# Layer norm, linear attention and routed experts: chunk 0 in two halves, and the last ones of the value rows behind VectorE's normalisation of chunk 1

## The diff under test

Of chunk 0 each step from the statistics to the transposed rows in SBUF is done in two halves of two tiles each (one batch), with a semaphore count for each half; the first half's transposes go to the bank `kv_ps_t`, the second half's to the second half of `feat[2]`, and the q and k projections of chunk 0 are four matmuls of 256 columns in place of two of 512. The warm-up transposes behind the turn fall from four to two and stand between the two halves. All later counts on these semaphores go up by one (`CB - 1`). GpSimd waits for VectorE's normalisation of chunk 1 before it writes the ones of the last four batches.

```diff
         xnT_bank = [kv_ps_t[:, :], feat[2][:, 0:512]]
+        first_xnT_bank = [kv_ps_t[:, 0:S], feat[2][:, 512:512 + S]]
...
             ones_of_v(ONES[0], ONES[1])
-            pool.wait_ge(xn_dve, 1)
+            pool.wait_ge(xn_dve, CB)
             ones_of_v(ONES[1], ONES[2])
             normalise(1)
+            pool.wait_ge(xn_dve, CB + 1)
             ones_of_v(ONES[2], ONES[3]).then_inc(mask_ready, 1)
             then(pool.iota(rank_i[:, :, :], [[0, RT], [-1, E]], base=E, channel_multiplier=0))
...
+            def turn_first_rows(h):
+                pe.wait_ge(xn_dve, h + 1)
+                for n in range(K):
+                    ins = pe.transpose(first_xnT_bank[h][:, n * P:(n + 1) * P], rows_all[:, K * h + n, 0:D], ident[:, :])
+                ins.then_inc(xnT_ps, 1)
+
+            def project_first(w, bank, h):
+                pe.wait_ge(xnT_ready, h + 1)
+                return pe.matmul(bank[:, h * S:(h + 1) * S], w[:, :], xnT[0][:, h * S:(h + 1) * S], start=True, stop=True)
...
             keep_warm(20)
-            turn_rows(0)
-            keep_warm(4)
+            turn_first_rows(0)
+            keep_warm(2)
             pe.wait_ge(wqk_in, 16 * 2)
+            turn_first_rows(1)
+            project_first(wq_sb, q_bank[0], 0)
+            project_first(wk_sb, k_bank[0], 0)
+            project_first(wq_sb, q_bank[0], 1).then_inc(qk_ps, 1)
+            project_first(wk_sb, k_bank[0], 1).then_inc(qk_ps, 1)
             for c in range(CHUNKS):
-                if c < EARLY:
+                if 0 < c < EARLY:
...
+            def first_deviation(h):
+                act.wait_ge(mv_ready, h + 1)
+                t = slice(h * K, (h + 1) * K)
+                act.activation(std[:, t], meanvar[:, t, 1], ACT.Sqrt, bias=ln_eps[:, 0:1]).then_inc(std_ready, 1)
+
+            def save_first_xnT(h):
+                act.wait_ge(xnT_ps, h + 1)
+                act.activation(xnT[0][:, h * S:(h + 1) * S], first_xnT_bank[h], ACT.Copy).then_inc(xnT_ready, 1)
...
-            deviation(0)
-            save_xnT(0)
+            for h in range(CB):
+                first_deviation(h)
+            for h in range(CB):
+                save_first_xnT(h)
             deviation(1)
...
+            def first_means(h):
+                half_stats(0, h)
+                dve.wait_ge(stats_ready, h + 1)
+                for t in range(h * K, (h + 1) * K):
+                    ins = dve.bn_aggr(meanvar[:, t, :], stats[:, t, :])
+                ins.then_inc(mv_ready, 1)
+
+            def first_normalise(h):
+                dve.wait_ge(std_ready, h + 1)
+                ts = slice(h * K, (h + 1) * K)
+                dve.reciprocal(rstd[:, ts], std[:, ts]).then_inc(rstd_ready, 1)
+                dve.wait_ge(rstd_ready, h + 1)
+                for t in range(h * K, (h + 1) * K):
+                    ins = dve.tensor_scalar(rows_all[:, t, 0:D], x_all[:, 0, t * D:(t + 1) * D] if h == 0 else
+                                            x_all[:, 1, (t - K) * D:(t - K + 1) * D],
                                             meanvar[:, t, 0:1], rstd[:, t:t + 1], ALU.subtract, ALU.mult)
                 ins.then_inc(xn_dve, 1)
 
...
-            for c in range(CHUNKS):
+            for h in range(CB):
+                first_means(h)
+            for h in range(CB):
+                first_normalise(h)
+            for c in range(1, CHUNKS):
                 row_stats(c, 1 if c >= 3 else 0)
```

More of the change, by code:

```diff
@@ L419, in normalise @@
             def normalise(c):
-                pool.wait_ge(rstd_ready, c + 1)
+                pool.wait_ge(rstd_ready, CB + c)
                 for t in range(c * CT, c * CT + NORM[c]):
@@ L456, in move @@
                                         rows_all[:, t, :], None).then_inc(x_moved, 16)
-            pool.wait_ge(xn_dve, CHUNKS)
+            pool.wait_ge(xn_dve, CB + CHUNKS - 1)
             moved = [0]
@@ L495, in turn_rows @@
                 due(pe, xn_ready, c)
-                pe.wait_ge(xn_dve, c + 1)
-                due(pe, xnT_ready, c - 1)
+                pe.wait_ge(xn_dve, CB + c)
+                if c > 1:
+                    pe.wait_ge(xnT_ready, CB + c - 2)
                 for n in range(CT):
@@ L500, in turn_rows @@
                 ins.then_inc(xnT_ps, 1)
+            def turn_first_rows(h):
[6 more added lines that the diff above has]
+                return pe.matmul(bank[:, h * S:(h + 1) * S], w[:, :], xnT[0][:, h * S:(h + 1) * S], start=True, stop=True)
             def project_qk(c):
                 s = c % 2
-                pe.wait_ge(xnT_ready, c + 1)
+                pe.wait_ge(xnT_ready, CB + c)
                 due(pe, qk_saved, 2 * c - 2)
@@ L540, in project_late_q @@
             def project_late_q():
-                pe.wait_ge(xnT_ready, CHUNKS)
+                pe.wait_ge(xnT_ready, CB + CHUNKS - 1)
                 v_in(pe, CB * CHUNKS)
@@ L786, in _ @@
             act.activation(warm[:, :], ln_eps[:, :], ACT.Sqrt)
+            def first_deviation(h):
[5 more added lines that the diff above has]
+                act.activation(xnT[0][:, h * S:(h + 1) * S], first_xnT_bank[h], ACT.Copy).then_inc(xnT_ready, 1)
             def deviation(c):
-                act.wait_ge(mv_ready, c + 1)
+                act.wait_ge(mv_ready, CB + c)
                 t = slice(c * CT, (c + 1) * CT)
@@ L794, in save_xnT @@
             def save_xnT(c):
-                act.wait_ge(xnT_ps, c + 1)
+                act.wait_ge(xnT_ps, CB + c)
                 due(act, v_ps, 2 * c - 2)
@@ L949, in row_scale @@
             def row_scale(c):
-                dve.wait_ge(std_ready, c + 1)
+                dve.wait_ge(std_ready, CB + c)
                 t = slice(c * CT, (c + 1) * CT)
@@ L985, in normalise @@
             def normalise(c):
-                dve.wait_ge(rstd_ready, c + 1)
+                dve.wait_ge(rstd_ready, CB + c)
                 for t in range(c * CT + NORM[c], (c + 1) * CT):
                     ins = dve.tensor_scalar(rows_all[:, t, 0:D], x_all[:, t // K, (t % K) * D:(t % K + 1) * D],
+                                            meanvar[:, t, 0:1], rstd[:, t:t + 1], ALU.subtract, ALU.mult)
+                ins.then_inc(xn_dve, 1)
+            def first_means(h):
[12 more added lines that the diff above has]
+                                            x_all[:, 1, (t - K) * D:(t - K + 1) * D],
                                             meanvar[:, t, 0:1], rstd[:, t:t + 1], ALU.subtract, ALU.mult)
```

## What the kernel has to compute

```python
xn = _layernorm(x, axis=-1)
# attention: q, k, v = xn W + b, 16 heads of 8; features by relu(q rw), relu(k rw) + EPS (64 each)
kv   = einsum('bhsf,bhsd->bhfd', kp, v)
qkv  = einsum('bhsf,bhfd->bhsd', qp, kv)
norm = einsum('bhsf,bhf->bhs', qp, kp.sum(axis=2))
attn = (qkv / (norm[..., None] + EPS)) @ Wo + bo
# experts: top 1 of 8 by xn @ wr + br, gate from the first two probabilities
ffn  = gate * (gelu(xn @ w1[e] + b1[e]) @ w2[e] + b2[e])   # e = top 1 of the row
return x + attn + ffn
```

## Baseline

| | |
|---|---|
| median of 3 runs | 200.37 us (199.73 to 204.09) |
| the profiled execution's own time | 199.55 us |
| its span in the profile | 197.8 us |
| TensorE matmul busy | 190.7 us (96% of the span) |
| VectorE, ScalarE, GpSimd busy | 136.1, 134.0, 95.0 us (69%, 68%, 48%) |
| chain that ended last, by engine | TensorE 80%, VectorE 8%, ScalarE 7%, issue 3%, DMA 1% |

### Profiler output for the unedited kernel

The page is one execution under the profiler, slowest core; times in us unless marked ns, Lnnn a source line. Parts: engine busy times, 40 slices in busy tenths (PEclk is TensorE's granted clock), DMA queues, the critical chain, the costliest instruction groups (busy, mean ns, idle before and its releaser), DMA issues.

```text
span 197.8 us, 7119 instructions
## 1 busy us (share of the span) xinstructions
PE 190.7 (96%) x2345; PEld 152.6 (77%) x2345; DVE 136.1 (69%) x482; ACT 134.0 (68%) x323; POOL 95.0 (48%) x129
## 2 busy tenths in 40 slices
PE   6699999999999999999999999999999999999994
PEld 6376767565666666666689999999999999976673
DVE  5889996678978777777745554555545555468992
ACT  3278869698888877777756565565665656647851
POOL 4739750000277777777003445454454554552930
PEclk9999999999999999999999999999999999999999
DMA  4740299900692841111375667876777771016962
GB/s 132 212 129 15 73 252 188 155 7 0 191 285 67 264 162 50 54 57 57 75 212 176 161 185 223 208 216 196 210 223 196 224 205 51 30 55 200 340 218 97
DMA packets 28242, 29.92 MB, mean 151 GB/s; under 512 B 4000, under 2 KB 20928, under 8 KB 28208
## 3 DMA queue, kind: packets, MB, share of 16 engines
q1 hardware_dynamic: 25936, 24.79, 47.5%
q0 software_dynamic: 2272, 4.69, 6.9%
HBM read 20.02 MB, written 9.45 MB: 149 GB/s over the span
## 4 chain that ended last, share of the span: by engine, by line
PE 80%; DVE 8%; ACT 7%; issue 3%; DMA 1%; DVEq 0%; ACTq 0%
PE feat L730 18%; PE o_bank L744 9%; PE feat L744 9%; PE feat L576 7%; PE feat L594 7%; PE kv_bank L611 6%; PE o_bank L639 6%; PE o_bank L651 3%; PE feat L506 3%; PE feat L507 3%; PE kv_bank L621 2%; DVE rows_all L988 2%; DVE attn_tok L1123 2%; PE o_bank L517 1%; PE feat L517 1%
## 5 line engine op out<-in xcount | busy, mean ns | idle before, releaser
L902 ACT ACTIVATE q_all<-feat,b_T 128x128 f32<-128x128 f32 x156 | 44.4, 368 | 29.1 <-PE feat L730 29.1
L481 POOL DMA_INDIRECT token_y<-k_all,slots_all x39 | 37.3, 957 | 45.9 <-DVE k_all L1203 44.9
L455 POOL DMA_INDIRECT sorted_x<-rows_all,place_i x32 | 31.1, 972 | 35.1 <-issue 35.1
L730 PE MATMUL feat<-v_all,w_slot 128*128 128x128 f32 x312 | 41.3, 275 | 0.4 <-issue 0.4
L730 PEld LDWEIGHTS feat<-v_all,w_slot 128*128 128x128 f32 x312 | 38.0, 192 | 0.8 <-issue 0.8
L1195 DVE SCALAR_TENSOR_TENSOR gated_b<-b_all,slots_all,out_row 128x128 f32<-128x128 f32 x39 | 13.8, 354 | 10.7 <-issue 10.7
L744 PE MATMUL o_bank<-w_sb,q_all 128*128 x160 | 21.2, 275 | 0.0
L842 ACT ACTIVATE k_feat<-feat 128x512 f32<-128x512 f32 x16 | 9.5, 596 | 15.8 <-PE feat L576 15.7
L744 PE MATMUL feat<-w_sb,q_all 128*128 x152 | 20.1, 275 | 0.0
L744 PEld LDWEIGHTS o_bank<-w_sb,q_all 128*128 128x128 f32 x160 | 19.4, 192 | 0.0
L576 PE MATMUL feat<-rw_bd,k_all 32*128 32x256 f32 x256 | 18.3, 400 | 0.2 <-ACT q_feat L855 0.2
(11 more groups left out here) (170 smaller groups left out, 320.7 us busy)
## 6 DMA issues: line engine op xcount, KB each, us to landing
w_slot<-in_w SPq DMA_DIRECT2D x39, 256.0 KB, 3.3
sorted_x<-ones_f SPq DMA_DIRECT2D x4, 650.0 KB, 11.7
x_all<-in_x SPq DMA_DIRECT2D x7, 256.0 KB, 4.9
w_sb<-token_y SPq DMA_DIRECT2D x3, 512.0 KB, 6.4
slots_all<-sorted_x SPq DMA_DIRECT2D x23, 65.0 KB, 3.2
out<-x_all SPq DMA_DIRECT2D x5, 256.0 KB, 3.2
out<-x_all SPq DMA_DIRECT2D x6, 128.0 KB, 1.8
token_y<-k_all,slots_all POOLq DMA_INDIRECT x39, 3.4
```

The costliest lines, as they stand in the source:

```text
L455: pool.indirect_dma_start(sorted_x, bass.IndirectOffsetOnAxis(ap=place_i[:, t:t + 1], axis=0), rows_all[:, t, :], None).then_inc(x_moved, 16)
L481: pool.indirect_dma_start(token_y, bass.IndirectOffsetOnAxis(ap=slot_rows[j % SLOT_RING][:, D + 1:XW].bitcast(I32), axis=0), y_sb[j % Y_RI ...
L730: ins = pe.matmul(bank[:, a * P:(a + 1) * P], w1_slot[j % W1_RING][:, a * P:(a + 1) * P], xsT[j % X_RING][:, :], start=True, stop=True)
L902: act.activation(hidden_T[j % H_RING][:, a * P:(a + 1) * P], hid_bank[j % HID][:, a * P:(a + 1) * P], ACT.Gelu, bias=b1_T[:, bass.ds(e * I ...
```

## Measured

The kernel now needs 0.63% less time.

The time after is 199.74 us, the median of 20 runs (198.6 to 201.69), against 201.51 us for 20 runs of the kernel before beside them (199.73 to 204.09). The ratio is 0.9937 with a 95% interval of 0.9911 to 0.9963: 1.3 us faster (0.0063 x 200.37), with 0.7 to 1.8 us inside the interval. That is a gain clear of noise, and far under 2%.

What follows compares the result with a forecast made beforehand. TensorE was taken to wait for chunk 1's normalised rows, then to be the chain itself. The wait removes 1.1 us and the halves about nothing: 200.37 - 1.1 = 199.3 us, 8 times in 10 between 198.4 and 200.4.

Steps and rivals of the forecast that it cites:

- The held tile: VectorE's normalisation of chunk 1: one tile took 1466 ns against median 347, read as 1.1 us of hold by GpSimd's writes.
- The moved writes hold nothing up: GpSimd's last ones, put behind chunk 1, should not hold up VectorE's statistics of chunk 2, 0.87 us for four.
- The path that was named for a slower kernel: At chunk 2: moved writes (1.05 us) delay GpSimd's tiles and hold up VectorE, halves add waits: 201.4 us; no separate chance.
- The halves give about nothing: Chunk 0 in halves starts q and k projections about 1 us earlier, but TensorE then only waits longer for chunk 1.
- the whole 1.1 us put down to the wait: At chunk 1's normalisation: putting GpSimd's last ones behind it takes 1.1 us off the path.
- start of 8.85 us for chunk 1: TensorE's turn of chunk 1's normalised rows would start near 8.85 us instead of 9.96.
- The lead carries to the end: Behind the turn of chunk 1 TensorE runs without a gap, so the 1.1 us should carry to the end.
- within 2%: Whole kernel's time: chance 0.96 of changing by no more than this, 0.02 each for faster or slower by over 2%.

## Looking back

### Why the prediction was right, and where its split was not

**The held tile is the main cause, and it was read right.** The prediction took the 2.05 us of VectorE's three tiles of chunk 1 for a hold of 1.1 us by GpSimd's write of the last ones. The change brings the three tiles to 1.04 us, and the longest tile from 1466 to 453 ns. With the halves kept and GpSimd's wait taken out, the tile of 1471 ns came back and no lead was left behind the projections. With eight more writes behind the last ones it took 3494 ns, and ended within 0.1 us of the last of the twelve writes. In the profile of the kernel after whose warm-up took 4.32 us TensorE starts on chunk 1 at 8.78 us in place of 9.96; the kernel is 0.63% faster (0.9937, 0.9911 to 0.9963), and in a second set of runs 0.31% (0.9969, 0.9937 to 1.0002).

The Trainium skill (SBUF — State Buffer, "Who interferes with whom") says that VectorE's `tensor_scalar` can take the port pair that it shares with GpSimd, and that one of the two then blocks fully. The trace agrees on the block: 346 ns for a tile alone, 3494 beside the writes. By the records it differs on the length and on who blocks. The page says that the pair is held for one instruction, by the one that issues first; here the tile is on record as begun at 8.4 us, ahead of the first write at 8.75, and is held through twelve writes. Whether the recorded start is also the moment at which a port is taken, no run shows.

**The moved writes hold nothing up: right.** Beside them the statistics of chunk 2 take 0.86 us for four, and two take 0.47 us at 11.94 us with no write beside them. (The prediction compared two stretches of 0.87 us and held the one at 3.01 us to be free of writes; six writes ran beside that too, from 2.92 us on.) In the kernel before the same four, behind the held tile, took 1.21 us and ended with it:

```profile
8.60 1.21 DVE L940 BATCH_NORM_STATS2 stats<-x_all 128x6 f32<-128x128 f32 x4
```

So the change freed them as well, and the three tiles of chunk 2 take 1.01 us as before. The path that was named for a slower kernel, the hold moving to chunk 2, did not come.

**"The halves give about nothing", and the whole 1.1 us put down to the wait: this step missed.** The change has two parts: chunk 0 is prepared in two halves, and GpSimd waits before its last writes. The wait alone brought the turn of chunk 1 to 9.23 us, 0.73 us earlier and not 1.1. TensorE was the next to be late: its k projection of chunk 0 ran from 8.38 us, and the turn follows it in order. The row stood in the profile before, the same projection at 8.41 us for 1.02 us, up to 9.43 (recorded ends of matmuls reach a little into the next). With both parts, TensorE is done with chunk 0 by about 8.6 us, the rows are there at 8.63 in place of 8.75, and the turn starts at 8.78: the other 0.45 us. Alone the halves brought no lead in the one profile of them, since the held tile came last; TensorE only waited 1.07 us for it in place of 0.52. The prediction's own start of 8.85 us for chunk 1 needed both parts, and the sum came out because both were made; of the 1.18 us the wait alone earns 0.73.

**The lead carries to the end: right for the projections, and not shown after them.** At ScalarE's table load behind the projections (29.91 us before) the leads are 0.76 us with the wait alone and 1.19 with the whole change, within 0.03 of those at the turn. The first profile of the kernel after has only 0.55 us. There the 20 warm-up transposes took 4.53 us, against 3.74 in the profile before, at a granted clock that the rows give as 1.00 throughout; the same instructions took 4.32 in a second profile of the same kernel, 4.00 in one with the 2 MB load of the expert weights w2 issued later, and 4.27 with the wait alone, so this is not shown to be a cost of the change. Then TensorE stood still for 1.55 us near 57 us, and 1.82 us in the second profile (what it may wait for is told in the last section). With the lead of 0.55 us that leaves 1.0 us of the 1.4 by which the faster kernel's first profile is longer in span; the other 0.4 us was not traced. In an execution without such a stop (the whole change, with that later load) the span was 196.3 us against 197.8. The times do not settle how much of a lead of 1.19 us arrives: 1.3 us by the first comparison (0.7 to 1.8), 0.6 us by the second (0.0 to 1.3).

**The time.** 199.3 us was forecast, and the median is 199.74, with 200.37 x 0.9937 = 199.1 by the ratio. The range of 198.4 to 200.4 holds both, and "within 2%" had 0.96.

### What to carry to other kernels

When an instruction takes four times its median, look on the other engines for what ends when it ends; here a run of GpSimd's writes could go behind it for nothing. Before the whole excess is booked as gain, ask which engine would be the next to be late: the end of TensorE's own work on the chunk before was in the profile, 0.5 us ahead of the end of the wait, and it took 0.45 of the 1.18 us back until the second half of the change moved it. A gain of half a per cent is better shown in the traces, by the start of one step and by a checkpoint behind it, than by one execution's span or by a dozen times that spread over 2%.

### What the runs showed of the hardware that was not expected

- VectorE's normalisation of a tile is held through a whole run of GpSimd's writes: 1466 ns beside four of them, 3494 beside twelve, 346 alone. Beside GpSimd's own normalisation of a tile it takes up to 453 ns. VectorE's statistics beside the same writes are not held when no held tile stands ahead of them (268 to 279 ns each). Behind one they are: four of them were begun at their usual pace while the tile was still on record, and all ended within 0.01 us of it (625 to 1210 ns with four writes, 2652 to 3239 with twelve). So VectorE takes up further instructions during the hold; what is late is the end of the tile and of all behind it.
- With eight more writes, the profiled execution lost more than the writes lasted: after 2.55 us without work TensorE ran at a granted clock of 0.50 for some 3 us, which cost 1.66 us on top of the hold's 2.10. After waits of 0.52 and 1.07 us at the same step the clock stayed at 1.00.
- TensorE stopped for 1.55 to 1.82 us in the middle of one out projection, for nothing that the chain names, in four of seven profiles: both of the kernel after, the halves alone, and the kernel before with eight more of GpSimd's writes. The stop does not belong to a step of the kernel. It comes after TensorE's 580th matmul each time, which is the tenth of 16 of the projection in the kernel after and the twelfth in the kernel with more writes; with the wait alone the weight loads pause for 0.40 us after the 580th too. Here are these rows of the kernel after (second profile), of the kernel with more writes, and of the wait alone:

```profile
56.06 0.60 PE L669 MATMUL o_bank<-wo_sb,attn_T 128*32 128x128 f32 x10
58.47 0.42 PE L669 MATMUL o_bank<-wo_sb,attn_T 128*32 128x128 f32 x6 [1.82 <-issue]
```

```profile
60.99 0.63 PE L654 MATMUL o_bank<-wo_sb,attn_T 128*32 128x128 f32 x12
63.42 0.51 PE L654 MATMUL o_bank<-wo_sb,attn_T 128*32 128x128 f32 x4 [1.80 <-issue]
```

```profile
56.45 0.39 PEld L652 LDWEIGHTS o_bank<-wo_sb,attn_T 128*32 128x32 f32 x12 [0.37 <-issue]
57.25 0.14 PEld L652 LDWEIGHTS o_bank<-wo_sb,attn_T 128*32 128x32 f32 x4 [0.40 <-issue]
```

The profile also records a DMA queue of the kind "instruction". One of its packets, of 16 KB, lands shortly ahead (times in us):

| kernel | packet, start to landing | 580th weight load | 581st matmul | from landing to the 581st |
|---|---|---|---|---|
| after, first profile | 56.18 to 57.39 | 56.93 | 58.86 | 1.47 |
| after, second profile | 55.70 to 56.90 | 56.28 | 58.47 | 1.57 |
| halves alone | 57.05 to 58.26 | 57.61 | 59.81 | 1.55 |
| more writes | 60.72 to 61.92 | 61.24 | 63.42 | 1.50 |
| before | 55.21 to 56.42 | 57.51 | 57.75 | 1.33 |
| wait alone | 54.64 to 55.84 | 56.74 | 57.25 | 1.41 |
| after, load of w2 later | 50.57 to 51.54 | 56.23 | 56.34 | 4.80 |

In the four with a stop the packet landed 0.5 to 0.7 us after TensorE had come to its 580th weight load, in the others 0.9 to 4.7 us ahead of it. In the six that have the load of w2 there, TensorE goes on 1.3 to 1.6 us after the landing, and with that load later the packet started 5.1 to 5.6 us sooner than in the same kernel with the load at its old place. This points to TensorE waiting for its own instructions, which came late beside the load of w2. It is read from the times of seven executions; no run moved the packet alone.

- A stop of the same length did not do the same to the clock: after 1.82 us it stayed at 1.00 in the second profile of the kernel after, and fell to 0.50 between 61 and 62 us with the halves alone, where TensorE had gone on at 59.81.
